# First queries on VectorE, first passes ahead of later key pieces, and later blocks' statistics beside the units

## The edit

Four things are reordered or moved; the arithmetic is the same.

- Warm-up transposes ahead of the first turn of x go from six to two, with three behind it. VectorE, not ScalarE, copies the turned x of block 0 and writes its high queries. VectorE's statistics of block 1 stand around the first row maximum, those of block 2 in unit 12.
- TensorE turns windows 0 and 1, makes two passes, and only then turns windows 2 to 5, and later two more behind each pair of passes; before, windows 2 and 3 were turned ahead of the passes.
- `TURNED_BY_VECTOR` goes from 9 to 10: ten windows get a whole copy by ScalarE and a low part by GpSimd, three are left to VectorE, and ScalarE's high copies of the last two stand in units 0 and 1.
- Block 1 is turned, projected and split in units 4, 5 and 10 (before: ahead of the units, 1 and 2); block 2 in units 21, 22 and 23 (before: 6, 8 and 9). GpSimd normalizes block 1 behind four split windows and two groups of the context, and block 2 a tile each in units 16 to 18. One pass moves from unit 10 to unit 14.

```diff
@@ -45,7 +45,7 @@
 W_RING = 2
 WARM_UP = 10
 WARM_FOLD = 4
-WARM_NORM = 6
+WARM_NORM, WARM_ROWS = 2, 3
 EPS = 1e-5
 
 
@@ -70,7 +70,7 @@
 
 STAGE_UNITS = 12
 SECOND_ROW_UNIT = 11
-TURNED_BY_VECTOR = 9
+TURNED_BY_VECTOR = 10
 GATHER_UNIT = 21
 
 PLACES_UNDER_WAY, FETCHES_UNDER_WAY = 3, 2
@@ -144,7 +144,7 @@
     ROW_UNIT = UNITS - 1
 
 
-    FIRST_BLOCK_PASSES = [0, 1, 1, 0, 1, 1, 1, 1, 1, 1, 1, 0, 1, 1, 1, 2, 2, 2, 2, 2, 2, 2, 2, 1, 0, 0]
+    FIRST_BLOCK_PASSES = [0, 1, 1, 0, 1, 1, 1, 1, 1, 1, 0, 0, 1, 1, 2, 2, 2, 2, 2, 2, 2, 2, 2, 1, 0, 0]
     assert len(FIRST_BLOCK_PASSES) == UNITS
     assert sum(FIRST_BLOCK_PASSES) == SLOTS_UNTIL[2] - SLOTS_UNTIL[0]
     assert sum(FIRST_BLOCK_PASSES[0:SECOND_ROW_UNIT - 1]) >= SLOTS_UNTIL[1] - SLOTS_UNTIL[0]
@@ -375,16 +375,20 @@
 
 
 
-        QK_UNIT = {1: 1, 2: 8}
-        TURN_X_UNIT = {2: 6}
-        SPLIT_UNIT = {1: 2, 2: 9}
+        QK_UNIT = {1: 5, 2: 22}
+        TURN_X_UNIT = {1: 4, 2: 21}
+        SPLIT_UNIT = {1: 10, 2: 23}
         ROWS_UNIT = SECOND_ROW_UNIT + 2
 
+        THIRD_BLOCK_UNIT = 12
+        LAST_KEYS_UNIT = [0, 3]
+        THIRD_BLOCK_ROWS = [16, 17, 18]
+
 
         def window_bank(w):
-            return ps[:, [2, 3, 5, 6][w - TURNED_BY_VECTOR] if w >= TURNED_BY_VECTOR else w % 4, :]
-
-        assert NW == TURNED_BY_VECTOR + 4
+            return ps[:, [3, 5, 7][w - TURNED_BY_VECTOR] if w >= TURNED_BY_VECTOR else w % 4, :]
+
+        assert NW == TURNED_BY_VECTOR + 3
 
         def row_bank(r):
             return UB[1] if r == 1 else MPAIR[:, 0, :]
@@ -423,7 +427,7 @@
             return shared[:, E * P + (u % P_RING) * 2 * P * BLOCK_TILES[0]:][:, 0:len(js) * n].rearrange("p (k n) -> p k n", n=n)
 
         def x_home(b):
-            return [UB[0], ps[:, TURNED_BY_VECTOR % 4, :], UB[1]][b]
+            return UB[1] if b else UB[0]
 
         def flat(pair):
             return pair.rearrange("p k n -> p (k n)")
@@ -605,13 +609,18 @@
                 nc.gpsimd.tensor_tensor(rstd[:, which, tiles(b)], veps[:, which, tiles(b)],
                                         minus_half[:, tiles(b)], ALU.pow).then_inc(rstd_ready, 1)
 
+            def normalize_tile(k, i):
+                which, b = k // NB, k % NB
+                t = FIRST_TILE[b] + i
+                last = nc.gpsimd.tensor_scalar(norm[:, t, :], tok[:, t, :], mv[:, which, t, 0:1],
+                                               rstd[:, which, t:t + 1], ALU.subtract, ALU.mult)
+                if i == BLOCK_TILES[b] - 1:
+                    last.then_inc(norm_ready, 1)
+
             def normalize(k):
-                which, b = k // NB, k % NB
                 pool.wait_ge(rstd_ready, k + 1)
-                for t in range(FIRST_TILE[b], FIRST_TILE[b] + BLOCK_TILES[b]):
-                    last = nc.gpsimd.tensor_scalar(norm[:, t, :], tok[:, t, :], mv[:, which, t, 0:1],
-                                                   rstd[:, which, t:t + 1], ALU.subtract, ALU.mult)
-                last.then_inc(norm_ready, 1)
+                for i in range(BLOCK_TILES[k % NB]):
+                    normalize_tile(k, i)
 
             inverse_deviation(0)
 
@@ -623,8 +632,6 @@
             step(nc.gpsimd.memset(ch[:, FULL, C:CA].bitcast(F32), 0.0))
             nc.gpsimd.memset(ch[0:TAIL, FULL, C:CA].bitcast(F32), 1.0).then_inc(ones_ready, 1)
             pool.wait_ge(ones_ready, 1)
-            inverse_deviation(1)
-            normalize(1)
 
             def split_ctxT(w):
                 js = window_chunks(w)
@@ -647,8 +654,8 @@
                 split_ctxT(w)
             for g in range(0, 2):
                 split_ctx(g)
-            inverse_deviation(2)
-            normalize(2)
+            inverse_deviation(1)
+            normalize(1)
             for w in range(4, 7):
                 split_ctxT(w)
             split_ctx(2)
@@ -664,6 +671,11 @@
                 pool.wait_ge(ex_used, u - P_RING + 1)
                 nc.gpsimd.tensor_tensor(ex_pair(ex_lo, u % P_RING, js, n), ex_whole(u, js, n),
                                         ex_pair(ex_hi, u % P_RING, js, n).bitcast(F32), ALU.subtract).then_inc(pool_lo_ready, 1)
+                if u == THIRD_BLOCK_UNIT + 3:
+                    inverse_deviation(2)
+                    pool.wait_ge(rstd_ready, 3)
+                if u in THIRD_BLOCK_ROWS:
+                    normalize_tile(2, THIRD_BLOCK_ROWS.index(u))
 
             pool.wait_ge(pool_lo_ready, len(POOL_LO))
             pool.wait_ge(row_ready, 2)
@@ -799,29 +811,24 @@
 
             def copy_qk(b):
                 act.wait_ge(qk_made, b + 1)
-                if b == 0:
-                    act.wait_ge(fold_copied, 1)
                 nc.scalar.activation(q_hi[:, span(b)], UB[1][0:CA, 0:width(b)], ACT.Identity,
                                      bias=bias_col[:, :]).then_inc(q_hi_ready, 1)
 
-            copy_x(0)
             copy_ctxT_hi(0)
             copy_ctxT_hi(1)
-            copy_qk(0)
             copy_ctxT_whole(0)
             copy_ctxT_whole(1)
-            for w in range(2, TURNED_BY_VECTOR - 1, 2):
+            for w in range(2, TURNED_BY_VECTOR, 2):
                 copy_ctxT_hi(w)
                 copy_ctxT_hi(w + 1)
                 copy_ctxT_whole(w)
                 copy_ctxT_whole(w + 1)
-            copy_ctxT_hi(TURNED_BY_VECTOR - 1)
-            copy_ctxT_whole(TURNED_BY_VECTOR - 1)
-            copy_x(1)
-            for w in range(TURNED_BY_VECTOR, NW):
+            for w in range(TURNED_BY_VECTOR, NW - 2):
                 copy_ctxT_hi(w)
 
             def beside_first_block(i):
+                if i < 2:
+                    copy_ctxT_hi(NW - 2 + i)
                 for b, unit in TURN_X_UNIT.items():
                     if i == unit:
                         copy_x(b)
@@ -966,15 +973,21 @@
                 ins.then_inc(dve_step, 1)
                 dve.wait_ge(dve_step, steps[0])
 
-            def statistics(which, b):
+            def tile_sums(which, b):
                 for t in range(BLOCK_TILES[b]):
                     last = nc.vector.bn_stats(stats[:, which, FIRST_TILE[b] + t, :], tok[:, FIRST_TILE[b] + t, :])
                 step(last)
+
+            def variances(which, b):
                 for t in range(BLOCK_TILES[b]):
                     last = nc.vector.bn_aggr(mv[:, which, FIRST_TILE[b] + t, :], stats[:, which, FIRST_TILE[b] + t, :])
                 step(last)
                 nc.vector.tensor_scalar(veps[:, which, tiles(b)], mv[:, which, tiles(b), 1], EPS, None,
                                         ALU.add).then_inc(var_ready, 1)
+
+            def statistics(which, b):
+                tile_sums(which, b)
+                variances(which, b)
 
             def split_q(b):
                 dve.wait_ge(q_hi_ready, b + 1)
@@ -1022,15 +1035,21 @@
                 last = nc.vector.tensor_scalar(norm[:, t, :], tok[:, t, :], mv[:, 0, t, 0:1], rstd[:, 0, t:t + 1],
                                                ALU.subtract, ALU.mult)
             last.then_inc(first_norm, 1)
-            dve.wait_ge(x_later_in, 16)
-            statistics(0, 1)
-            statistics(0, 2)
+
+            dve.wait_ge(x_turned, 1)
+            nc.vector.tensor_copy(xT[:, span(0)], x_home(0)[:, 0:width(0)]).then_inc(x_copied, 1)
+            dve.wait_ge(qk_made, 1)
+            dve.wait_ge(fold_copied, 1)
+            nc.vector.tensor_scalar(q_hi[:, span(0)], UB[1][0:CA, 0:width(0)], bias_col[:, :], None, ALU.add).then_inc(q_hi_ready, 1)
             split_q(0)
             for s in range(SLOTS_UNTIL[0]):
                 reduce_max(s)
             finish_max(0)
+            dve.wait_ge(x_later_in, 16)
+            tile_sums(0, 1)
             row_max(0)
-            for w in range(TURNED_BY_VECTOR, NW - 1):
+            variances(0, 1)
+            for w in range(TURNED_BY_VECTOR, NW - 2):
                 split_window(w)
 
             def post(b, i):
@@ -1212,8 +1231,10 @@
                             split_first(e)
                         if b == NB - 1 and i == SPLIT_2.get(e):
                             split_second(e)
-                    if b == 0 and i == 0:
-                        split_window(NW - 1)
+                    if b == 0 and i in LAST_KEYS_UNIT:
+                        split_window(NW - 2 + LAST_KEYS_UNIT.index(i))
+                    if b == 0 and i == THIRD_BLOCK_UNIT:
+                        statistics(0, 2)
                     if b == 0 and i == SECOND_ROW_UNIT - 2:
                         finish_max(1)
                     if b + 1 < NB and i == MAX_UNIT:
@@ -1339,7 +1360,7 @@
                 pe.wait_ge(ctx_in[js[0] // NATURAL_GROUP], 16 if js[-1] < FULL else 32)
                 if 4 <= w < TURNED_BY_VECTOR:
                     pe.wait_ge(ctxT_f_ready, w - 3)
-                elif w >= TURNED_BY_VECTOR + 2:
+                elif w >= NW - 2:
 
                     pe.wait_ge(max_reduced, SLOTS_UNTIL[0] - (NW - 1 - w))
                 elif w >= TURNED_BY_VECTOR:
@@ -1374,7 +1395,7 @@
```

(32 more changed lines are left out.)

## What the kernel has to compute

```python
x = x + tanh(g_xattn[0]) * attention(layernorm(x), ctx)   # q = x Wq + bq; k = ctx Wk + bk; v = ctx Wv + bv
                                                          # softmax(q k^T / sqrt(128)) v
x = x + tanh(g_ffn[0]) * ffn(layernorm(x))
# ffn: route_w = softmax(x Wr + br); the two largest of 8 kept and divided by their sum
#      expert e: relu(x W1[e] + b1[e]) W2[e] + b2[e]; the sum is weighted with the routing
```

## Where the time went without the edit

| | before |
|---|---|
| median of 3 runs | 278.17 us (276.67 to 278.26) |
| profiled execution, own time / span | 278.24 us / 276.3 us |
| PE (TensorE matmul) busy | 268.3 us, 97% |
| DVE (VectorE) busy | 211.1 us, 76% |
| ACT (ScalarE) busy | 187.0 us, 68% |
| POOL (GpSimd) busy | 109.4 us, 40% |
| granted TensorE clock, mean | 0.994 |

### One profiled run, no edit

The page is one execution under the profiler, slowest core; times in us unless marked ns, Lnnn a source line. Parts: engine busy times, 40 slices in busy tenths (PEclk is TensorE's granted clock), DMA queues, the critical chain, the costliest instruction groups (busy, mean ns, idle before and its releaser), DMA issues.

```text
span 276.3 us, 5071 instructions
## 1 busy us (share of the span) xinstructions
PE 268.3 (97%) x1662; PEld 247.9 (90%) x1662; DVE 211.1 (76%) x406; ACT 187.0 (68%) x338; POOL 109.4 (40%) x144
## 2 busy tenths in 40 slices
PE   7999999999999999999999999999999999999794
PEld 7777989999999999999889999998889989999693
DVE  4888978897486997889448588776797896565686
ACT  2897565445674655665587888988457556999581
POOL 3899992556700030000003463740044343464620
PEclk9999999999999999999999999999999999999899
DMA  6700020000099000000000231464011010233112
GB/s 190 270 2 0 2 78 0 2 1 2 0 273 333 14 0 2 0 1 4 0 2 0 76 102 62 133 180 144 21 31 29 25 36 23 86 87 82 44 50 83
DMA packets 18486, 17.08 MB, mean 62 GB/s; under 512 B 2411, under 2 KB 14941, under 8 KB 18461
## 3 DMA queue, kind: packets, MB, share of 16 engines
q1 hardware_dynamic: 17372, 15.31, 18.4%
q0 software_dynamic: 640, 1.31, 1.7%
q10 hardware_dynamic: 448, 0.14, 0.2%
HBM read 13.34 MB, written 3.42 MB: 61 GB/s over the span
## 4 chain that ended last, share of the span: by engine, by line
PE 83%; DMA 6%; DVE 4%; ACT 2%; issue 2%; POOL 2%; ACTq 0%; DVEq 0%; POOLq 0%
PE ps L1462 9%; PE ps L1488 9%; PE ps L1463 9%; PE ps L1489 9%; PE ps L1490 9%; PE ps L1464 9%; PE ps L1384 8%; DMA w_raw<-y_slots,slot 5%; PE ps L1589 3%; PE ps L1575 3%; DVE pmax L989 2%; PE ps L1564 2%; PE ps L1324 2%; PE ps L1566 1%; PE ps L1565 1%
## 5 line engine op out<-in xcount | busy, mean ns | idle before, releaser
L896 ACT ACTIVATE ex_hi<-ps 128x768 fp32r<-128x768 f32 (+1 forms) x78 | 57.0, 731 | 55.8 <-PE ps L1464 54.9
L1204 DVE TENSOR_TENSOR ex_lo<-ps,ex_hi 128x768 fp32r<-128x768 f32 (+1 forms) x66 | 58.4, 885 | 22.9 <-ACT ps L900 21.1
L989 DVE TENSOR_REDUCE pmax<-ps 128x1 f32<-128x512 f32 (+2 forms) x74 | 62.4, 875 | 10.6 <-PE ps L1384 9.9
L1488 PE MATMUL ps<-ex_hi,ctx_both 128*97 128x384 f32 (+1 forms) x153 | 49.8, 325 | 0.0
L900 ACT ACTIVATE ps<-ps 128x768 f32<-128x768 f32 (+1 forms) x66 | 49.6, 752 | 0.0
L1463 PE MATMUL ps<-q_lo,ctxT_hi 96*128 96x384 f32 (+1 forms) x153 | 49.1, 321 | 0.0
L1464 PE MATMUL ps<-q_hi,ctxT_lo 96*128 96x384 f32 (+1 forms) x153 | 48.6, 318 | 0.0
L1490 PE MATMUL ps<-ex_lo,ctx_both 128*97 128x384 f32 (+1 forms) x153 | 48.6, 318 | 0.0
L1489 PE MATMUL ps<-ex_hi,ctx_both 128*96 128x384 f32 (+1 forms) x153 | 48.6, 318 | 0.0
L1462 PE MATMUL ps<-q_hi,ctxT_hi 97*128 97x384 f32 (+1 forms) x126 | 42.4, 337 | 0.3 <-DVE ex_lo L1204 0.2
L1384 PE MATMUL ps<-ctxT_hi,q_hi 97*128 97x512 f32 (+1 forms) x104 | 34.0, 399 | 0.6 <-DVE pmax L989 0.6
(11 more groups left out here) (227 smaller groups left out, 549.9 us busy)
## 6 DMA issues: line engine op xcount, KB each, us to landing
raw<-in_ctx_dram SPq DMA_DIRECT2D x6, 384.0 KB, 6.1
w_raw<-in_L_ffn_W_dram SPq DMA_DIRECT2D x8, 256.0 KB, 4.0
raw<-in_L_ffn_W_dram SPq DMA_DIRECT2D x8, 256.0 KB, 6.4
raw<-in_L_ffn_b_dram SPq DMA_DIRECT2D x8, 256.0 KB, 3.4
shared<-routing SPq DMA_DIRECT2D x8, 192.0 KB, 3.0
x_slots<-shared SPq DMA_DIRECT2D x1, 1088.0 KB, 6.3
y_slots<-shared SPq DMA_DIRECT2D x17, 64.0 KB, 1.5
shared<-in_L_ffn_b_dram SPq DMA_DIRECT2D x1, 512.0 KB, 4.9
```

The lines of the kernel that those rows point to most:

```text
L896: nc.scalar.activation(ex_pair(ex_hi, u % P_RING, js, n), scores, ACT.Exp)
L989: nc.vector.tensor_reduce(pmax[:, FIRST_TILE[ROUND_BLOCK[r]] + t, place:place + 1], max_home(s)[:, 0:w], AX.X, ALU.max).then_inc(max_reduc ...
L1204: nc.vector.tensor_tensor(ex_pair(ex_lo, u % P_RING, js, n), whole, ex_pair(ex_hi, u % P_RING, js, n).bitcast(F32), ALU.subtract).then_inc ...
L1488: nc.tensor.matmul(dst[0:CA, :], ch[:, j, :], hi, start=(j == first), stop=False)
```

## Timing with the edit

The kernel now needs 1.5% more time.

| | before | changed |
|---|---|---|
| median of 10 runs | 276.62 us (275.87 to 278.72) | 281.61 us (279.41 to 282.12) |
| ratio | | 1.0154 (95% interval 1.0118 to 1.0190) |
| profiled execution, own time / span | 278.24 / 276.3 us | 279.55 / 277.8 us |
| granted TensorE clock, mean | 0.994 | 1.000 |
| PE / DVE / ACT / POOL busy | 268.3 / 211.1 / 187.0 / 109.4 us | 266.3 / 211.5 / 186.9 / 110.2 us |

The account below looks back on a forecast made before the run. Three engines run nearly gapless before the first unit, which ScalarE decides; afterwards TensorE is nearly always busy. 278.2 + 0.9 + 0.3 + 0.1 - 0.5 regained in the first units gives 279.0 us, range 276.8 to 280.6.

Parts of the forecast that it names:

- later side work: Behind the first unit, with TensorE nearly always busy: moved side work only fills holes.
- block 1's turn: Moved behind the start, 0.5 us of TensorE: fills a hole that ScalarE leaves, or costs up to 0.5 us.
- the first unit was not later: Start: the first unit waits for ScalarE's 20th copy, done at 19.8 us, so it starts about 0.9 us later.
- little is won there: Start: first turn 0.8 us and first queries about 0.6 us earlier, but maxima end at about 17.4 to 17.7, as before.
- VectorE late for good: Rival: unit 12's statistics and more two-pass units, with ScalarE's delay, give about 281.5 us; slower by over 1%: 0.08.
- The statistics in unit 12: Third block's statistics on VectorE, about 1.3 us, meet idle time of 0.4 to 0.7 us per unit; may cost 0.2 us.
- One more two-pass unit: Units paced by VectorE, 16 maxima in 17.46 us: one more such unit takes the place of a pass elsewhere.
- The high copies between the first exponentials: ScalarE, first units: two high copies now stand between the first exponentials, with nothing won there; no separate price.

Follow-up runs that it names:

- the mended kernel: Changed kernel with block 1's turn and product in units 5 and 6 and its split in unit 8: 278.22 us, ratio 1.0034 to before; with 16 unread transposes 278.39 us.

## Afterwards

### Why the prediction was wrong

The forecast was 279.0 us and no change beyond 1%; measured were 281.61 against 276.62 us, a ratio of 1.0154 (1.0118 to 1.0190). The sum began at 278.2 us, the median of three executions; the median of ten was 276.62 us. So it forecast a loss of 0.8 us, where 5.0 us lie between the medians and 3.0 to 3.3 us between executions at the same TensorE clock.

**Main cause: two new waits of TensorE for VectorE, in the units.** Block 1's side work was moved behind the start without room between VectorE's step and TensorE's. In unit 4 TensorE turned block 1 into a bank whose last key window VectorE split only at the end of its own unit 3 (26.45 to 26.99 us; TensorE started at 27.10). In unit 11 the second row maximum waited 1.10 us for the low part of block 1's queries, which VectorE wrote behind its unit 10. TensorE is ahead of VectorE there: when it reaches unit 11, VectorE has only just received unit 10's exponentials. With VectorE's split of block 1's queries moved from unit 10 to unit 7 alone, the stretch from the first exponential to block 1 fell from 55.42 to 54.27 us; with the turn and product one unit later alone, to 54.59 us; with that and the split in unit 8 together, to 53.36 us and the time to 278.22 us, where the kernel before has 52.35 us and 276.65 us. So the two waits are 2.06 of the 3.07 us that this stretch lost. The stretch is about as long a loss as the 3.0 to 3.3 us between the kernels at the same clock, and the rest of the span, from block 1 to its end, hardly differs: 202.8 us in a profile of the kernel before at a clock of 1.000 (with 16 transposes that nobody reads near its end), 202.9 in the changed kernel, 203.0 with both waits gone. The Trainium skill (PSUM — Partial Sum Buffer, Engine vs sequencer instructions) says that VectorE's queue is strictly first in, first out and that matmuls start in program order. That agrees with the trace: the values that stand behind the waiting row maximum began only at 42.04 us.

**The step that failed: later side work was said only to fill holes, and block 1's turn to fill one or to cost up to 0.5 us of TensorE.** That priced the work and not the wait that its place sets: unit 4 to 5 took 1.21 us longer, of which the one-unit delay gave back 0.83 us. The wait at unit 11 was not in the sum at all. The prediction followed queries and keys up to the first unit and did not list, for every moved step, which wait reads its semaphore next and in which unit.

**A second step failed: the first unit was not later.** Forecast was 0.9 us later, by ScalarE's 20 copies from 7.8 us on with 0.8 us of waiting, done at 19.8 us. They began at 7.25 us, waited 1.03 us, and ended at 18.31 us, because each pair took about 0.95 us start to start and not 1.1: the shown durations overlap, as they do in the kernel before (two copies of 1.11 us from 11.45 us on, the next at 12.41). The first scores began at 18.45 us, against 18.94 before, behind TensorE's own turning of the row maximum and the key windows, without idle time. So ScalarE did not decide the first unit in this profile, though only 0.14 us lay between. That half microsecond is no sure gain: with an unchanged start the first exponential of the kernel before was at 19.95 and 19.51 us in two profiles, and that of the changed start at 19.40 to 19.97 us in six.

**Right at the start was that little is won there.** The first queries came 1.5 us earlier, more than the 0.6 us forecast, but the first pass over the keys also needed ScalarE's second high copy and began only at 8.76 us, and VectorE then waited for the third pass, 0.46 us measured against 0.5 us forecast, because pieces two to five are turned behind the second pass. The maxima ended at 16.96 us, 17.44 before.

**The rival named in the prediction, VectorE late for good, did not come about.** It was priced at about 281.5 us; that this is close to the measured 281.61 us is chance. The statistics in unit 12 cost nothing visible: unit 12 to 14 took 4.15 us before and 4.15 us after. One more two-pass unit cost 0.44 us at unit 14 and gave back 0.48 us at unit 10.

**The high copies between the first exponentials did cost time, as the prediction feared without a price.** Unit 0 to 1, with the first of the two, took 1.49 us, not 1.01 us. This and block 1's turn, which had been worked in the start beside VectorE's maxima and takes 0.3 us among the units (with it in unit 5, unit 5 to 6 took 2.23 us, before 1.91 us), would make up most of the 1.0 us that is left in the stretch when both waits are gone. This is read from the traces; no run undid these two alone, so it is not shown.

**A second part of the difference in medians is the clock, and its share stays open.** Each kernel has executions with a mean TensorE clock of 0.994 or less, some 2 us longer than the others: 23 of 45 for the kernel before, 8 of 13 for the changed one. In the three profiles at 0.994 the clock fell to about half behind TensorE's wait for the gathered rows near the end. The medians of the ten timed runs of each (5.0 us apart) happen to lie on different levels, the mean of the ratio (1.5%, 4.3 us) between them, the same-level difference is 3.0 to 3.3 us. With 16 transposes that nobody reads put in that wait, none of 35 executions of three kernels was at 0.994, and the changed kernel was 3.3 us behind the kernel before (280.26 against 276.99 us). Whether the change makes the fall more frequent is not settled by these counts.

**Also open:** with both waits gone, the time is 1.4 to 1.5 us above the kernel before at full clock, the stretch only 1.0 us. TensorE's time without useful work at the gathered rows (filler and idle together) was 1.78 and 2.41 us in two profiles of the kernel before, and 2.23, 3.75, 2.41 and 4.23 us in those of the changed and the mended kernel, without and with the filler. This may be the rest; it was not tested. The device times also gained more from each single mend (1.6 and 1.3 us at a clock of 0.994) and less from both (1.5 us at full clock, 1.9 us with the filler) than the stretch did (1.15, 0.83 and 2.06 us); the varying gathers may be why, but no run shows it.

### What to carry to other kernels

When a step moves to another unit of a pipelined loop, list who waits for it next and in which unit, and leave as many units between the two as the waiting engine is ahead of the working one; one number in a table (unit 10 or unit 7) was worth 1.15 us here, one unit more for the turn 0.83 us. Where TensorE is nearly always busy, moved side work takes its time along: what left units 6 to 10 of the kernel before (1.46 us) came back as 1.39 us in later units. So what was hidden beside VectorE's maxima in the start should stay there. Compare executions of a kernel by their granted clock before explaining a difference of 1%.

### What the runs showed of the hardware

- An idle time of TensorE of about 2 us (1.78 us in the kernel before, 2.10 us with the earlier split, 2.29 us with the later turn) can be followed by some 3 us near half clock (in the kernel before from about 260.2 us, 1.1 us after matmuls had resumed); idle times of 2.23 us in the changed kernel and 2.41 us with both waits gone were not, so the length of the idle time alone does not tell. Such executions take about 2 us longer. Filling the wait with 16 transposes (1.91 us) left no execution at 0.994, though 11 of 35 executions still had 0.997 or 0.998 in the mean.
- A chain of gathers issued one at a time by GpSimd varies: its last issue was at 258.84 us in one profile of the changed kernel and at 260.72 us in another of the same code with the filler (which started 0.5 us later in the first unit), and the end of the kernel followed.
